# A deformable-convolution kernel: the 64-channel gather stage written out, its corners weighted from PSUM and summed on TensorE

## What was changed

The four loops of the stage are written out over the 32 tiles. Within a tile:

- POOL gives the gathers their indices straight from `IDX2`. There are three gather buffers in place of two, and POOL waits for `weighted`, the multiply three tiles back, from the fourth tile on.
- VectorE copies the 36 weights to PSUM (bank 5) and multiplies out of place, from `G2` (SBUF) and the weights (PSUM) into `PR2`, ordered by corner. Both additions, `A2` and `SM2` are gone, and the memsets of `SM2` too.
- TensorE takes each of the five pieces as a matmul against the identity in place of a transpose, four times, once a corner, summed in PSUM (`summed`). This both transposes and adds. It then does w2 and w3 of the tile before (`mixed`). Odd tiles use PSUM banks 6 and 7, even ones 0 and 1.
- ScalarE moves the result in two instructions, one tile ahead of the ReLU.

```diff
-        G2 = [bot.f32(KK, 4 * CB) for _ in range(2)]
-        IS2 = [bot.f32(KK, dt=I32) for _ in range(2)]
-        WS2 = [bot.f32(KK * 4) for _ in range(2)]
-        A2 = bot.f32(KK, 2 * CB)
-        SM2 = [bot.f32(5 * 128) for _ in range(2)]
+        G2 = [bot.f32(KK, 4 * CB) for _ in range(3)]
+        PR2 = [bot.f32(4, KK * CB) for _ in range(2)]
...
-                for p in range(2):
-                    pool.memset(SM2[p], 0.0).then_inc(pool_step, 1)
...
-                with pool.Fori(0, NT // 2) as t2:
-                    for p in range(2):
-                        pool.wait_ge(g2_free, 1)
...
+                for t in range(NT):
+                    if t >= 3:
+                        pool.wait_ge(weighted, b * NT + t - 2)
+                    for k in range(KK):
+                        pool.indirect_dma_start(G2[t % 3][:, k, :], None, table64,
+                                                bass.IndirectOffsetOnAxis(ap=IDX2[:, t, k:k + 1], axis=0)).then_inc(g2_ready[t % 3], 16)
...
+                def summed(t):
+                    pe.wait_ge(weighted, b * NT + t + 1)
+                    for i in range(5):
+                        rows = 128 if i < 4 else CB
+                        for q in range(4):
+                            last = mm(ps[0:rows, 6 * (t % 2) + i // 4, (i % 4) * 128:(i % 4 + 1) * 128],
+                                      PR2[t % 2][:, q, i * 128:i * 128 + rows], ident_s[:, :],
+                                      start=(q == 0), stop=(q == 3))
+                    last.then_inc(smt_ps, 1)
+                def mixed(t):
+                    p = t % 2
+                    pe.wait_ge(smt_ready, 2)
...
+                summed(0)
+                for t in range(1, NT):
+                    summed(t)
+                    mixed(t - 1)
+                mixed(NT - 1)
...
+                staged2(0)
+                for t in range(NT):
+                    if t + 1 < NT:
+                        staged2(t + 1)
+                    act.wait_ge(d_ready, 1)
+                    act.sem_inc(d_ready, -1)
+                    af(H2[t % 2], ps[0:CB, 2, 0:128], ACT.Relu, scale=bnf[:, 2:3], bias=bnf[:, 3:4]).then_inc(h2_ready, 1)
...
+                def weigh(t):
+                    w = ps[:, 5, (t % 2) * KK * 4:(t % 2 + 1) * KK * 4]
+                    v.tensor_copy(w, W4_2[:, t, :, :].rearrange("p k c -> p (k c)")).then_inc(dve_step, 1)
...
+                    uses = b * ((NT + 2 - t % 3) // 3) + t // 3 + 1
+                    dve.wait_ge(g2_ready[t % 3], uses * 16 * KK)
+                    if t >= 2:
+                        dve.wait_ge(smt_ps, b * NT + t - 1)
+                    v.tensor_tensor(PR2[t % 2].rearrange("p q (k c) -> p k q c", k=KK),
+                                    G2[t % 3].rearrange("p k (q c) -> p k q c", q=4),
+                                    w.rearrange("p (k q) -> p k q", q=4).unsqueeze(3).to_broadcast([128, KK, 4, CB]),
+                                    ALU.mult).then_inc(weighted, 1)
```

More of the change, by code:

```diff
@@ L242, in program @@
         mask_ready = sem("mask_ready")
-        g2_ready0 = sem("g2_ready0")
-        g2_ready1 = sem("g2_ready1")
-        g2_free = sem("g2_free")
-        sm_ready = sem("sm_ready")
-        sm_free = sem("sm_free")
+        g2_ready = [sem(f"g2_ready{i}") for i in range(3)]
+        weighted = sem("weighted")
         smt_ps = sem("smt_ps")
@@ L277, in program @@
         ts_free = [ts_free0, ts_free1]
-        g2_ready = [g2_ready0, g2_ready1]
         def chunk(n):
@@ new lines, in mixed @@
+                def mixed(t):
+                    p = t % 2
+                    pe.wait_ge(smt_ready, 2)
+                    pe.sem_inc(smt_ready, -2)
+                    for i in range(5):
+                        rows = 128 if i < 4 else CB
+                        last = mm(ps[0:CB, 2, 0:128], w2_s[0:rows, i, :], SMT2[p][0:rows, i, :],
+                                  start=(i == 0), stop=(i == 4))
+                    last.then_inc(d_ready, 1)
+                    pe.wait_ge(h2_ready, 1)
+                    pe.sem_inc(h2_ready, -1)
+                    pe.wait_ge(e_free, 1)
+                    pe.sem_inc(e_free, -1)
+                    for oh in range(CH):
+                        last = mm(ps[:, 3 + p, oh * 128:(oh + 1) * 128], w3_s[:, oh * 128:(oh + 1) * 128],
+                                  H2[p], start=True, stop=True)
+                    last.then_inc(e_ready, 1)
@@ L1221, in _ @@
             dve.sem_inc(off_free, 2)
-            dve.sem_inc(g2_free, 2)
-            dve.sem_inc(sm_free, 2)
             dve.sem_inc(e_free, 2)
@@ L1575, in residual @@
-                def residual(t, p):
+                    uses = b * ((NT + 2 - t % 3) // 3) + t // 3 + 1
[6 more added lines that the diff above has]
+                                    ALU.mult).then_inc(weighted, 1)
@@ L1577, in residual @@
+                def residual(t):
+                    p = t % 2
                     dve.wait_ge(e_ready, 1)
                     dve.sem_inc(e_ready, -1)
-                    at = bass.ds(t * 128, 128)
+                    at = slice(t * 128, (t + 1) * 128)
                     for oh in range(CH):
@@ L1582, in residual @@
                                                       bn3s[:, oh:oh + 1], X[:, oh, at], op0=ALU.mult, op1=ALU.add)
-                    last.then_inc(dve_step, 1)
-                    dve.wait_ge(dve_step, 1)
-                    dve.sem_inc(dve_step, -1)
-                    dve.sem_inc(e_free, 1)
-                sample(0, 0, 0)
-                with dve.Fori(0, NT // 2 - 1) as t2:
-                    for p in range(2):
-                        sample(2 * t2 + 1 + p, t2 + p, 1 - p)
-                        residual(2 * t2 + p, p)
-                sample(NT - 1, NT // 2 - 1, 1)
-                for p in range(2):
-                    residual(NT - 2 + p, p)
+                    last.then_inc(e_free, 1)
+                weigh(0)
+                weigh(1)
+                for t in range(2, NT):
+                    weigh(t)
+                    residual(t - 2)
+                residual(NT - 2)
+                residual(NT - 1)
                 dve.drain().then_inc(arrived, 1)
```

63 lines of the change are left out of this document (5 added, 58 removed).

## What the kernel has to compute

```python
off = conv3x3(h, woff) + boff                      # 27 channels
o, mask = off[:, :18].reshape(B, 9, 2, H, W), sigmoid(off[:, 18:])
y, x = o[:, :, 0] + base_y, o[:, :, 1] + base_x    # where each tap reads
samp = bilinear(h, y, x) * mask                    # 4 corners, 4 weights
out = einsum('bckhw,ock->bohw', samp, w2) + b2     # 576 -> 64
h = relu(bn2(out))
h = bn3(einsum('bchw,oc->bohw', h, w3))            # 64 -> 256
x = relu(h + x)
```

## Where the time went without the edit

| | us |
|---|---|
| median of three runs | 6743.86 (6741.82 to 6747.35) |
| profiled execution | 6756.29 |
| its span, first to last instruction | 6754.5 |
| gather stage of the 64-channel layer, first image | 1792.2 to 2263.5 |
| the same, second image | 5157.2 to 5627.9 |

### One profiled run, no edit

The page is one execution under the profiler, slowest core; times in us unless marked ns, Lnnn a source line. Parts: engine busy times, 40 slices in busy tenths (PEclk is TensorE's granted clock), DMA queues, the critical chain, the costliest instruction groups (busy, mean ns, idle before and its releaser), DMA issues. The chain is left out here.

```text
span 6754.5 us, 126038 instructions
## 1 busy us (share of the span) xinstructions
PE 5435.1 (80%) x38156; PEld 3718.1 (55%) x38156; DVE 4984.3 (74%) x12163; ACT 3472.2 (51%) x6593; POOL 2022.4 (30%) x2338
## 2 busy tenths in 40 slices
PE   5999989998533579878869999899985336798788
PEld 3777757776322444454437777577753225444544
DVE  4999979995333479759959998799953334797698
ACT  3888868884100135415538887688841001354254
POOL 0000000000377247427600000000003772574275
PEclk9999999999655789989989999999986557899899
DMA  2000000000222379759910000000002224797699
GB/s 66 3 3 3 3 21 3 3 3 26 61 82 83 115 264 409 293 190 410 390 47 3 3 3 3 21 3 3 3 27 65 82 83 117 286 409 275 211 410 361
DMA packets 369614, 819.33 MB, mean 121 GB/s; under 512 B 109346, under 2 KB 196709, under 8 KB 368386
## 3 DMA queue, kind: packets, MB, share of 16 engines
q0 software_dynamic: 193536, 679.59, 26.3%
q1 hardware_dynamic: 175874, 137.17, 7.2%
HBM read 709.75 MB, written 94.26 MB: 119 GB/s over the span
## 5 line engine op out<-in xcount | busy, mean ns | idle before, releaser
L1476 DVE TENSOR_SCALAR_CACHE_REDUCE arena<-ps 128x512 f32<-128x512 f32 x2048 | 1395.4, 682 | 88.9 <-DVEq L1475 86.8
L1496 DVE TENSOR_TENSOR arena<-ps,arena 128x512 f16<-128x512 f32 x2048 | 1404.5, 686 | 31.9 <-DVEq L1495 21.6
L637 POOL DMA_INDIRECT arena<-corners,arena x1152 | 1090.1, 946 | 985.1 <-POOLq L628 596.1
L767 PEld LDWEIGHTS ps<-arena 128*128 128x128 f16 x16384 | 1056.8, 97 | 553.3 <-issue 241.7
L1031 ACT ACTIVATE arena<-arena 128x1024 f32<-128x1024 f32 x1024 | 1175.7, 1148 | 323.2 <-ACTq L1029 323.2
L1038 ACT ACTIVATE arena<-ps 128x512 f16<-128x512 f32 x2048 | 1186.8, 592 | 236.0 <-ACTq L1037 220.6
L752 PE MATMUL ps<-arena 128*128 128x512 f16 x4096 | 1224.2, 381 | 85.1 <-PEq L750 81.2
L767 PE MATMUL ps<-arena 128*128 x16384 | 1248.9, 219 | 14.2 <-PEq L763 12.8
L781 PE MATMUL ps<-ident_s,arena 128*128 128x128 f32 x8192 | 1244.6, 274 | 0.0
L1165 ACT ACTIVATE ps<-arena 128x256 f32<-128x256 f32 x1152 | 549.0, 478 | 1015.1 <-DMA arena<-corners,arena 984.5
L1654 DVE SCALAR_TENSOR_TENSOR ps<-arena,ps 128x256 f32<-128x256 f32 x2304 | 957.7, 484 | 129.8 <-DVEq L1648 80.7
(11 more groups left out here) (131 smaller groups left out, 4303.3 us busy)
## 6 DMA issues: line engine op xcount, KB each, us to landing
corners<-arena SPq DMA_DIRECT2D x256, 256.0 KB, 3.8
arena<-corners,arena POOLq DMA_INDIRECT x1728, 9.5
arena<-arena SPq DMA_DIRECT2D x192, 64.0 KB, 1.9
arena<-in_wd SPq DMA_DIRECT2D x4, 2304.0 KB, 8.2
X<-in_x SPq DMA_DIRECT2D x2, 4096.0 KB, 12.4
attn_scratch<-arena SPq DMA_DIRECT2D x256, 32.0 KB, 1.5
arena<-attn_scratch SPq DMA_DIRECT2D x16, 512.0 KB
corners<-arena SPq DMA_DIRECT2D x128, 64.0 KB, 2.2
```

The costliest lines, as they stand in the source:

```text
L637: pool.indirect_dma_start(G3[slot].rearrange("p a c -> p (a c)"), None, table256, bass.IndirectOffsetOnAxis(ap=IDX3[:, 4 * g + t, k:k + 1] ...
L767: last = mm(ps[:, 6 + p, 0:2 * D], part[:, g % 4, k * 128:(k + 1) * 128], V[:, bass.ds(j * NHEAD + 2 * pair + h, 1), :, :].rearrange("p o ...
L1476: v.tensor_scalar(S[p][:, g * CHUNK:(g + 1) * CHUNK], ps[:, g % 2, :], float(D) ** -0.5 / QK_SCALE ** 2, -3.0e38, ALU.mult, ALU.max, accum ...
L1496: v.tensor_tensor(P2[:, g % 4, :], ps[:, 2 + g % 4, :], P1[:, g % 4, :], ALU.subtract).then_inc(p2_ready, 1)
```

## Timing with the edit

Faster: a run takes 2.8% less time than it did.

| | before | after |
|---|---|---|
| median in the runs taken side by side, us | 6744.83 (6741.82 to 6751.48, 8 runs) | 6559.31 (6546.33 to 6567.70, 8 runs) |
| profiled execution, us | 6756.29 | 6562.89 |
| span, us | 6754.5 | 6561.2 |
| mean granted clock of TensorE | 0.888 | 0.933 |

After over before is 0.9722, with a 95% interval of 0.9711 to 0.9732. The medians are 185.5 us apart; the forecast was a gain of 186 us and 6558 us.

What follows compares the result with a forecast made beforehand. POOL's issue of gathers was taken as the bound. Per image 95.8 us saved, less 3.3 for the tail, plus 0.5 for memsets; twice that, 186 us, off 6743.9 gives 6558 us, range 6545 to 6620.

Steps and rivals of the forecast that it cites:

- The bound, POOL's issue of gathers: 64-channel gather stage: only shortening POOL's row shortens it; gather stream 456.1 us becomes 360.3 us per image.
- The mechanism of the long gathers: A gather issued under a VectorE instruction with both inputs in SBUF waits for its end; 2.31 us a tile.
- The terms of POOL's row: Per tile, index copies going saves 0.74 us and stalls going saves 2.31 us: 14.32 becomes 11.27 us.
- rival (a): Gather under the multiply: the stall has another cause and stays, 31 x 2.05 us per image, 6685 us; chance 0.05.
- The wait for `weighted`: POOL's wait before reusing a gather buffer: the multiply three tiles back is 18 us old, so it costs nothing.
- VectorE: Multiply stays 2.56 us, at most twice that; some 3.4 us of work, at most 6, in 11.27: no bound.
- TensorE hidden under POOL: Clock rises within each summing: 6.9 us, with the rest 9.8 to 11.4 a tile, narrowly hidden under POOL's 11.27.
- Rival (b): TensorE becomes the bound because its clock stays low: 13.3 us a tile against 11.27, 6685 us; chance 0.07.
- Rival (c): TensorE's summing: weight loads do not overlap, tile 22 us at the low clock, 7235 us, slower; chance 0.03.
- The tail: Last gather's end to last residual's end: 15.19 us becomes 18.5, between 16.0 and 23.1; 3.3 us lost per image.
- The memsets: Dropping the two memsets of `SM2` ahead of a barrier gains 0 to 1.6 us per image, taken as 0.5.
- The rule weighed against the change: Trainium skill page: VectorE's `tensor_tensor` does not stall a DMA, so the multiply's 2.05 us stall would stay: 6685 us.

Runs made afterwards that it cites:

- experiment 1: Changed kernel with the 36 weights copied to SBUF instead of PSUM, so the multiply has two SBUF inputs again: 6652.3 us.
- experiment 2: Kernel before, with only the weights moved to PSUM, sums still on VectorE: 6663.9 us.
- experiment 4: Kernel before, with weights in PSUM and POOL's loop written out without index copies, sums still on VectorE: 6590.0 us.
- experiment 7: Changed kernel plus one useless 1152-value SBUF-to-SBUF VectorE instruction in tiles 2 to 31: a one-input copy, 6570.1 us; a two-input addition, 6596.3 us.
- experiment 3: Kernel before, with POOL's loop written out and gathers indexed straight from `IDX2`, without index copies: 6665.5 us.
- experiment 5: Changed kernel with two gather buffers instead of three, POOL waiting for the multiply two tiles back: 6555.2 us.
- experiment 6: Changed kernel with summing matmuls repeated: all five pieces twice, 80 records a tile, 6631.3 us; two pieces twice, 56 records, 6567.3 us.
- experiment 8: Changed kernel with gathers started once indices are ready, last ReLU done tile by tile on ScalarE, eight idle matmuls before the last summing: 6540.2 us.

## Review

### Why the prediction was right, and where it was not

**The bound, POOL's issue of gathers: right.** In the changed kernel each gather follows the one before it by 0.30 us, and the stage runs at their pace. The gather stream of image 1 is 359.9 us (1784.4 to 2144.33), forecast 360.3; the mean is 946 ns, the value taken from the earlier trace rows.

**The mechanism of the long gathers: right for this change, too narrow as a rule.** Experiments 1, 2, 4 and 7 move the stall with the operands and always show the end at 0.79 to 0.83 us after VectorE's instruction. But "both inputs in SBUF" is not the whole condition; the copy of experiment 7 stalls a gather with one.

**The terms of POOL's row: the sum was right, the split was wrong.** This is the step that missed: "1.04 us becomes the plain 0.30 us, 0.74 us a tile" and "2.31 us a tile" were treated as prices of their own. The change removes both, so only their sum, 3.05, counted, and that came: the period of the gathers is 11.25 us. Alone, the first was worth 1.26 us a tile (experiment 3), and the second, put back without the first, cost 1.44 plus nothing for the sums (experiment 1). For the same reason the price of **rival (a)**, "31 x 2.05" and a time of 6685, stood on a stall that was read in a period with the index copy in it, while the rival's kernel has none: with the stall back, experiment 1 measured 6652. (By another cause the stall might have kept its 2.05; no run has such a kernel.) My expectations for experiments 3, 1 and the addition of 7 missed by 32, 34 and 27 us, because the gather started elsewhere under VectorE's instruction than I had put it.

**The wait for `weighted` costs nothing: right,** and more so than the step says, since two buffers would do as well (experiment 5).

**VectorE: right.** The multiply is 2.55 to 2.56 us with an operand in PSUM and a strided output; the upper end of twice that did not come.

**TensorE hidden under POOL: right, but "if narrowly" was too wary.** The summing was reckoned at 6.9 us on average and takes 208.9 / 32 = 6.5. The rest of the tile was put between 2.84 and 4.44; it is 1.40 + 0.88 + 0.68 = 2.96, close to the high end of the clock, in nearly every tile (the last w3 of image 1 takes 1.07), since by the end of the summing the clock has risen. Together that is 9.5, just under the 9.8 to 11.4 of the text, with 1.8 us to spare. In experiment 6 the work could rise by 40 per cent with no effect, and only at twice the summing was TensorE the bound. The clock did not rise in the middle of each summing, as the step has it: one summing takes 4.86 us, all at the high clock, another 7.77. What the step missed is that this margin defends itself: at the three loads measured, the nearer TensorE came to the bound, the less it paused and the higher its clock was. **Rival (b)**, which needed full load at a low clock, did not occur at any of the three loads. The step's reading of the earlier trace rows, that such work raises the clock, held.

**Rival (c), weight loads that don't overlap: did not occur.** At the high clock a record is 0.12 us in experiment 6.

**ScalarE: right.** w3 waits 0.88 us after w2, as in the earlier trace rows, so the split transfer is hidden.

**The tail: right in size.** From the last gather's end to the last residual's end it is 2163.37 - 2144.33 = 19.0 us in image 1 and 17.1 in image 2, forecast 18.5 between 16.0 and 23.1. A summing of 7.76 and one of 6.23 us make most of the difference between the images. The 18.5 was picked between its ends and not derived, so that it is met this closely is in part luck, and so is a forecast that lies 1.3 us from the median: the eight runs of the changed kernel spread over 21 us.

**The memsets: mis-sized by 0.5 us, inside their bounds.** From POOL's first memset to TensorE's first work of the layer it was 5.95 us (1705.03 to 1710.98) and is 4.97 (1697.53 to 1702.50): 1.0 us an image, where I took 0.5 from 0 to 1.6.

**The rule weighed against the change** would have left a gather of 3 us under the multiply; there is none.

### What to carry to other kernels

A gather that POOL issues while VectorE runs on SBUF data can wait until that instruction is over; look at the ends of the long ones, and try first whether one small operand can move to PSUM, which here cost one line and was worth 80 us of the 186. The length of such a stall is, within 0.15 us, the instruction's end less the gather's start, so it hangs on where the gather falls, and two edits on the same row can't be priced apart from one profile: take each alone, or price only their sum. Before a sum is moved to another engine, ask what it is worth once the light edits are in; here it was 31 us.

### What the runs showed of the hardware

- **The end of a stalled gather is fixed.** It came 0.81 to 0.83 us after the end of VectorE's instruction, whether this took 0.81, 1.36 or 2.56 us and wherever in it the gather had started. A gather without a stall takes 0.946. One place does not fit: in experiment 8 the first gathers run under a row of short VectorE instructions with both inputs in SBUF, and the gather at 1784.60, 0.27 us into one of 0.67 us, takes 1.10 and ends 0.70 us after it.
- **Who starts first does not wait.** A gather that started before a multiply with two SBUF inputs and overlapped it took 0.95 (experiment 1), and a small copy from SBUF to SBUF that started under a stalled gather took 0.39 us instead of 0.18 and ended with it.
- **A copy from SBUF to SBUF with one input stalls a gather too** (1.09 us under a copy of 0.81 us). The residual does not: of its inputs the matmul's output is in PSUM and `X` in SBUF. In the kernel before, 60 gathers start under it, and all take 0.94 or 0.95 us.
- **More work on TensorE took less time for each record.** 40, 56 and 80 records a tile were granted 0.80, 0.90 and 1.00, and the summing of 80 took 9.64 us where that of 40 took 6.5 on average. Experiment 8's eight idle matmuls are meant to use the same thing. The last summing behind them took 4.75 us in both images, but no run has them alone, and single summings of 4.86 us stand in the changed kernel without them.
